# Transposing x on VectorE two pairs ahead, with a half Gram product in two passes

### What is the reference?

```python
z_l = h @ W_lang.T; z_g = h @ W_grav.T; v = h @ W_V.T
zn  = z_l / max(norm(z_l), EPS)
A_l = max(zn @ zn.T, 0) * not_eye
d2  = max(sq + sq.T - 2 * z_g @ z_g.T, 0)          # sq: row sums of z_g * z_g
A_g = exp(-d2 / (2 * sigma**2)) * not_eye
K_l = row_normalised(A_l * adj); K_g = row_normalised(A_g * adj)
K   = w * K_l + (1 - w) * K_g
x   = layernorm(h + (K @ v) @ W_O.T)
```

### Which lines change?

Rows of x for the next Gram no longer go through TensorE. The load fetches 32x32 blocks to their transposed places, and VectorE transposes within the blocks, in place. This is done for pair u + 2 in turn u. ScalarE and VectorE then split the result from SBUF.

The half Gram uses only the high part of x on its left side (two passes). What this leaves out is put into the projections, which multiply the low part of x by the whole of W rather than by its half. So the missing half of W is filled in once per layer, by turning blocks on TensorE (`mirror`, `mirrored`).

The first value block `v0` stands before the Gram in the turn, and the other items move. All loops are built with a hint on their branch back.

```diff
--- before.py
+++ after.py
...
+def hinted_loop(nc, engine, start, end):
+
+    return nc.Fori(start, end, engines=bass.OrderedEngineSet([engine.engine]), hint_back_edge=True)
+
...
+BLOCK = 32
+
+
+def pair_blocks(out, pair, b, quarter):
+
+    return out.rearrange("(g s) (i b) (t q a) -> g q b t (s i) a", s=b, b=BLOCK, q=P // BLOCK, a=BLOCK)[pair, quarter]
...
-        self.x_tr = sb("x_tr", [P, self.BATCHES * C // P, D])
...
+    def load_blocks(self, sp, pair):
+        for quarter in range(P // BLOCK):
+            rows = slice(BLOCK * quarter, BLOCK * (quarter + 1))
+            sp.dma_start(self.x_tr[rows].rearrange("p t (i a) -> p t i a", a=BLOCK),
+                         pair_blocks(self.out, pair, self.BATCHES, quarter)).then_inc(self.xtr_loaded, 16)
...
 
+
+MIRRORED = (((0, 1, 3), (1, 2, 4)), ((2, 3, 4), (3, 0, 1)))
+FREE_ROW = (3, 0, 0, 1)
+
...
-ATTEND = ("r0", "v0", "r1", "v1", "h0", "v2", "v3", "h1")
-FULL = ("t0", "t1", "t2", "r0", "t3", "v0", "r1", "v1", "h0", "v2", "v3", "h1",
-        "k0", "l0", "k1", "l2", "k2", "l1", "k3", "l3", "g0", "g2", "g1", "g3")
-TURNOVER = ("t0", "t1", "t2", "r0", "t3", "v0", "r1", "v1", "h0", "v2", "v3", "h1",
-            "a0", "a1", "a2", "a3", "b0", "b1", "b2", "b3",
-            "k0", "l0", "k1", "l2", "k2", "l1", "k3", "l3", "g0", "g2", "g1", "g3", "o0", "o1", "o2", "o3")
-SHORT = ATTEND + ("k0", "k1", "k2", "k3")
+OPENING = ("a0", "a1", "a2", "a3", "b0", "b1", "b2", "b3", "c0", "c1",
+           "l0", "l2", "l1", "l3", "d0", "d1", "g0", "g2", "g1", "g3")
+FULL = ("v0", "r0", "v1", "r1", "v2", "h0", "v3",
+        "k0", "l0", "h1", "k1", "l2", "k2", "l1", "k3", "l3", "g0", "g2", "g1", "g3")
+TURNOVER = ("v0", "r0", "v1", "r1", "v2", "h0", "v3", "a0", "a1", "a2", "a3", "b0", "b1", "b2", "b3",
+            "k0", "c0", "c1", "l0", "h1", "k1", "l2", "k2", "l1", "k3", "l3",
+            "o0", "o1", "o2", "o3", "d0", "d1", "g0", "g2", "g1", "g3")
+SHORT = ("v0", "r0", "v1", "r1", "v2", "h0", "v3", "k0", "h1", "k1", "k2", "k3")
...
             for layer in range(LAYERS):
-                with engine.Fori(layer * PAIRS // 2, (layer + 1) * PAIRS // 2 - 1) as two:
-                    turn(2 * two, 0, FULL, layer)
-                    turn(2 * two + 1, 1, FULL, layer)
-                turn((layer + 1) * PAIRS - 2, 0, FULL, layer)
-                turn((layer + 1) * PAIRS - 1, 1, TURNOVER if layer < LAYERS - 1 else SHORT, layer)
+                more = layer < LAYERS - 1
+                with hinted_loop(nc, engine, layer * PAIRS // 2, (layer + 1) * PAIRS // 2 - 1) as two:
+                    turn(2 * two, 0, FULL, layer, True)
+                    turn(2 * two + 1, 1, FULL, layer, True)
+                turn((layer + 1) * PAIRS - 2, 0, FULL, layer, more)
+                turn((layer + 1) * PAIRS - 1, 1, TURNOVER if more else SHORT, layer, more)
...
-            sp.wait_ge(ring_free, FIRST.filled("t3"))
-            sp.dma_start(x_tr[:], pair_rows(1)).then_inc(xtr_loaded, 16)
+            sp.wait_ge(xT_ready, ND)
+            operands.load_blocks(sp, 1)
             sp.wait_ge(ring_free, FIRST.filled("b3"))
...
                 if following is not None:
 
-                    sp.wait_ge(ring_free, order.filled("t3"))
-                    sp.dma_start(x_tr[:], pair_rows(following)).then_inc(xtr_loaded, 16)
+                    sp.wait_ge(xT_ready, ND * u + 2 * ND)
+                    operands.load_blocks(sp, following)
...
+                nc.scalar.activation(dst[:, LO, FREE_ROW[i], own], ring[:, bank, own], ACT.Copy).then_inc(hi_ready, 1)
...
+            def x_high(n, par, t):
+
+                act.wait_ge(xT_raw, ND * n + t + 1)
+                nc.scalar.activation(xT2[par][:, HI, t], x_tr[:, t], ACT.Copy).then_inc(xT_hi, 1)
...
+                def x_highs(*chunks):
+                    if ahead:
+                        for t in chunks:
+                            x_high(u + 2, par, t)
+
+                highs("v0")
                 halves_out(0, 0)
-                highs("t0")
                 halves_out(0, 1)
-                highs("t1", "t2")
                 halves_out(1, 0)
+                halves_out(1, 1)
                 exps(0)
-                highs("t3")
-                halves_out(1, 1)
-                highs("v0")
+                highs("v1")
                 exps(1)
-                highs("v1", "h0", "v2", "v3", "h1")
+                highs("v2", "h0", "v3")
                 if "a0" in names:
                     for name in ("a0", "a1", "a2", "a3", "b0", "b1", "b2", "b3"):
                         half_product_high(order, name)
-                highs("l0", "l2")
+                highs("l0", "h1", "l2")
                 normalise(0)
-                highs("l1", "l3", "g0")
+                highs("l1", "l3", "o0", "o1", "o2", "o3", "g0")
+                x_highs(0, 1)
+                highs("g2")
                 normalise(1)
-                highs("g2", "g1", "g3", "o0", "o1", "o2", "o3")
+                x_highs(2, 3)
+                highs("g1", "g3")
...
+            def mirrored(order, name):
+
+                dve.wait_ge(ring_full, order.filled(name))
+                bank, dst, at = order.bank(name), half2["cd".index(name[0])], 0
+                for k, lo, hi in MIRRORED[int(name[1])]:
+                    ins = nc.vector.tensor_copy(dst[:, HI, k, lo * P:hi * P], ring[:, bank, at:at + (hi - lo) * P])
+                    at += (hi - lo) * P
+                ins.then_inc(ring_free, 1)
...
+            def x_transposed(n, t):
+
+                dve.wait_ge(xtr_loaded, BLOCK_LOADS * n + BLOCK_LOADS)
+                nc.vector.transpose(x_tr[:, t], x_tr[:, t]).then_inc(xT_raw, 1)
+
+            def x_low(n, par, t):
+
+                dve.wait_ge(xT_hi, ND * n + t + 1)
+                nc.vector.tensor_tensor(xT2[par][:, LO, t], x_tr[:, t], xT2[par][:, HI, t].bitcast(F32),
+                                        ALU.subtract).then_inc(xT_ready, 1)
...
+                def x_transposes(*chunks):
+                    if ahead:
+                        for t in chunks:
+                            x_transposed(u + 2, t)
+
+                def x_lows(*chunks):
+                    if ahead:
+                        for t in chunks:
+                            x_low(u + 2, par, t)
+
+                lows("v0")
                 diagonals(0, 0)
-                lows("t0")
                 diagonals(0, 1)
                 squares(0)
-                lows("t1", "t2")
                 diagonals(1, 0)
-                cosines(0)
-                lows("t3")
-                gaussians(0)
                 diagonals(1, 1)
                 squares(1)
+                cosines(0)
+                gaussians(0)
                 normalisers(0)
                 combine(0)
-                lows("v0")
+                lows("v1")
                 cosines(1)
+                lows("v2", "h0")
                 gaussians(1)
                 normalisers(1)
                 combine(1)
-                lows("v1", "h0", "v2", "v3", "h1")
+                lows("v3")
                 if "a0" in names:
                     for name in ("a0", "a1", "a2", "a3", "b0", "b1", "b2", "b3"):
                         half_product_low(order, name)
                 residual(0)
-                lows("l0")
+                mirrors("c0", "c1")
+                lows("l0", "h1")
                 residual(1)
                 row_moments(0)
                 lows("l2")
@@ -1226,7 +1317,17 @@
                 lows("l1")
                 residual(3)
                 row_moments(1)
-                lows("l3", "g0", "g2", "g1", "g3", "o0", "o1", "o2", "o3")
+                lows("l3")
+                lows("o0", "o1", "o2", "o3")
+                mirrors("d0", "d1")
+                x_transposes(0, 1)
+                lows("g0")
+                x_transposes(2, 3)
+                lows("g2")
+                x_lows(0, 1)
+                lows("g1")
+                x_lows(2, 3)
...
-            def transpose_x(order, name):
-                bank, t = claim(order, name), int(name[1])
-                for i in range(BC):
-                    ins = nc.tensor.transpose(ring[:, bank, i * P:(i + 1) * P], x_tr[:, i, t * P:(t + 1) * P], ident[:])
-                ins.then_inc(ring_full, 1)
+            def mirror(order, *wanted):
+
+                for name in wanted:
+                    which = "cd".index(name[0])
+                    bank, src, at = claim(order, name, "ab"[which] + "3"), half2[which], 0
+                    for k, lo, hi in MIRRORED[int(name[1])]:
+                        for j in range(lo, hi):
+                            ins = nc.tensor.transpose(ring[:, bank, at:at + P],
+                                                      src[:, HI, j, k * P:(k + 1) * P].bitcast(F32), ident[:])
+                            at += P
+                    ins.then_inc(ring_full, 1)
...
-                    if which == 0 and order is FIRST:
-                        pe.wait_ge(xtr_loaded, 16)
```

(144 more changed lines are left out.)

### Where does the old version spend its time?

One profiled execution on the slowest core, in us unless ns is written; L12 is line 12 of the kernel. 1 busy time (PEld: TensorE's weight loads), 2 busy tenths in 40 slices (PEclk: granted clock), 3 DMA queues, 4 the chain that ended last, 5 costly groups with the idle time before them and its releaser, 6 DMA issues.

```text
span 2024.0 us, 33916 instructions
## 1 busy us (share of the span) xinstructions
PE 1976.0 (98%) x10560; PEld 1671.2 (83%) x10560; DVE 1361.4 (67%) x4168; ACT 930.8 (46%) x1898; POOL 469.6 (23%) x493
## 2 busy tenths in 40 slices
PE   6999999999999999999999999999999999999998
PEld 5888888886888888888888888788888888888886
DVE  6888888886566666666666665566666656666665
ACT  4777777775333343333333433333334334333333
POOL 4877878783000000000000000000000000000000
PEclk9999999999999999999999999999999999999999
DMA  2223333352311212112111121211121221121111
GB/s 85 105 101 117 104 114 104 114 189 87 104 63 62 73 68 81 68 62 83 62 62 62 64 71 54 104 63 63 62 73 62 74 82 62 63 82 63 62 42 63
DMA packets 82900, 161.04 MB, mean 80 GB/s; under 512 B 4203, under 2 KB 4971, under 8 KB 82828
## 3 DMA queue, kind: packets, MB, share of 16 engines
q1 hardware_dynamic: 82828, 160.26, 22.7%
HBM read 109.91 MB, written 50.33 MB: 79 GB/s over the span
## 4 chain that ended last, share of the span: by engine, by line
issue 70%; POOL 5%; POOLq 0%; ACT 0%; ACTq 0%
POOL l_rstd L945 2%; POOL l_rn L941 2%; POOL l_nmr L947 0%; POOLq L937 0%; POOLq L944 0%; POOLq L946 0%; POOLq L940 0%; ACT l_s L1008 0%; ACTq L775 0%; POOL l_expo L934 0%; POOL l_unread L936 0%; POOLq L113 0%
## 5 line engine op out<-in xcount | busy, mean ns | idle before, releaser
L1308 PE MATMUL wide<-l_uT,l_xT 128*128 128x512 f32 x1536 | 380.1, 397 | 0.0
L1248 PE MATMUL l_ring<-l_wvo,l_xT 128*128 128x512 f32 x1536 | 371.2, 394 | 0.0
L1248 PEld LDWEIGHTS l_ring<-l_wvo,l_xT 128*128 128x128 f32 x1536 | 283.8, 188 | 56.4
L1308 PEld LDWEIGHTS wide<-l_uT,l_xT 128*128 128x128 f32 x1536 | 281.6, 188 | 55.7 <-issue 0.5
L1048 DVE TENSOR_TENSOR l_uT<-l_ring,l_uT 128x512 fp32r<-128x512 f32 x256 | 177.0, 691 | 206.7 <-ACT l_uT L954 206.0
L954 ACT ACTIVATE l_uT<-l_ring 128x512 fp32r<-128x512 f32 x256 | 152.5, 596 | 329.7 <-PE l_ring L1248 329.7
L1248 PE MATMUL l_ring<-l_xT,l_wl 128*128 128x512 f32 x960 | 238.9, 390 | 0.0
L1248 PE MATMUL l_ring<-l_xT,l_wg 128*128 128x512 f32 x960 | 222.8, 389 | 0.0
L945 POOL TENSOR_TENSOR l_rstd<-l_ve,l_expo 128x2 f32<-128x2 f32 x64 | 44.1, 690 | 757.3 <-DVE l_nmean L1196 757.3
L1248 PEld LDWEIGHTS l_ring<-l_xT,l_wl 128*128 128x128 f32 x960 | 180.3, 188 | 38.3
L1248 PEld LDWEIGHTS l_ring<-l_xT,l_wg 128*128 128x128 f32 x960 | 180.2, 188 | 37.4
(11 more groups left out here) (139 smaller groups left out, 3016.4 us busy)
## 6 DMA issues: line engine op xcount, KB each, us to landing
l_x_tr<-out_x SPq DMA_DIRECT2D x32, 1024.0 KB, 5.4
l_x_res<-out_x SPq DMA_DIRECT2D x32, 1024.0 KB, 5.4
out_x<-l_s SPq DMA_DIRECT2D x64, 512.0 KB, 2.8
a_x_in<-in_x SPq DMA_DIRECT2D x32, 512.0 KB, 3.3
a_x_res<-in_x SPq DMA_DIRECT2D x32, 512.0 KB, 3.3
out_x<-a_yout SPq DMA_DIRECT2D x32, 512.0 KB, 2.8
l_stage_a<-in_wl SPq DMA_DIRECT2D x2, 1024.0 KB, 7.8
l_stage_b<-in_wg SPq DMA_DIRECT2D x2, 1024.0 KB, 10.9
```

Source lines behind the costliest of these rows:

```text
L1248: ins = nc.tensor.matmul(ring[:, bank], lhs(l, k), rhs(r, k), start=(n == 0), stop=(n == 3 * len(ks) - 1))
L1308: ins = nc.tensor.matmul(gram[:, i], xT2[par][:, l, k, i * P:(i + 1) * P], uT2[:, r, k, :, b * C:(b + 1) * C], start=(n == 0), stop=(n == ...
```

### What were the times without the change?

| | |
|---|---|
| median of three runs | 2026.19 us |
| the profiled execution | 2025.83 us, span 2024.0 us |
| TensorE matmuls busy | 1976.0 us, 98% |
| VectorE busy | 1361.4 us, 67% |
| ScalarE busy | 930.8 us, 46% |
| GpSimd busy | 469.6 us, 23% |
| DMA | 161.04 MB, 82900 packets |

### Did it help?

The edit saved 3.1% of the run time.

The changed kernel takes 1963.45 us (median of four, 1961.91 to 1964.84) against 2025.86 us before (2024.76 to 2027.81): ratio 0.9691, 95% interval 0.9674 to 0.9708. The forecast was 1955 us, 1938 to 1990. The span of the profiled execution went from 2024.0 to 1963.0 us.

What follows compares the result with a forecast made beforehand. TensorE was taken to bound the layers. From 2025.86 us, 75 us saved over 32 pairs and at most 2 us by hinted branches, against 2 us for mirrored blocks and 4 us for waits, gave 1955 us, range 1938 to 1990.

Steps and rivals of the forecast that it cites:

- what comes once: Outside the steady turns: 2 us for mirrored weight blocks, 4 us for new short waits, at most 2 us gained by hinted branches.
- That TensorE sets the pace and what leaves it leaves the end: In the layers: TensorE busy 939.85 of 940 us, so savings there shorten the run unless another engine or transfer becomes limit.
- The size of the turn: Each pair's turn in the layers, 45.83 us before: 2.35 us less TensorE time, 75 us over 32 pairs.
- the term for the turned blocks: Per pair, sixteen turned blocks of x leave TensorE, at 0.36 us for four: 1.44 us saved.
- The four matmuls fewer: Per pair, half Gram from 48 to 32 matmuls, projections from 60 to 72: four fewer, 0.91 us saved.
- The hinted branches: At the edges of loop turns: no gap seen there, so the hint gains at most 2 us.
- New short waits in the turn: The Gram finishes sooner, with VectorE's chains behind it: 4 us set aside for new short waits.
- VectorE has room: VectorE, busy 596 of 940 us in the layers, can take four more 512-column passes a pair, 2.8 us.
- The strongest way to slower: Load of x: 128 B packets cost 0.089 us like long ones, 56.6 us a pair, about 2370 us; slower overall 0.12.

### Why was the prediction right, and which terms were off?

The main cause: TensorE is busy without a gap in the layers (939.85 of 940 us before), and the change takes work off it. A turn fell from 45.83 to 43.08 us, some 85 us over the 31 turns outside the one between the layers. Another 3.4 us are slower turns of the second layer, most of them behind stops of VectorE, that are gone after the change. 27.3 us came back at the start, in the opening and between the layers, and the span fell by 61.0 us.

That the time came out within 9 us of the forecast is partly luck, as two misses pull opposite ways. All 32 turns were forecast to save 75 us and would save 88 at 2.75 us each, and the slower turns add 3.4. Against that, what comes once was put at 4 us net and came to 30: 6.2 at the start, 16.1 in the opening, 7.7 between the layers (a turn 5.0 us longer in place of 2.75 shorter), 0.2 in the last turn.

- **That TensorE sets the pace and what leaves it leaves the end: right.** With the three-pass Gram put back, and x still turned on VectorE, a turn took 43.99 us and the kernel 1974.15 us. So taking the turning of x off TensorE is worth 1.84 us a turn and the two passes 0.91 us.

- **The size of the turn, forecast 2.35 us less, measured 2.75: the term for the turned blocks was too small.** The forecast counted 1.44 us for sixteen blocks. They took 1.50 us, and each of the three groups slowed the twelve matmuls behind it from 2.72 to 2.84 us, 0.36 us more. The four matmuls fewer were as forecast, 4 x 0.227 = 0.91 us.

- **What comes once: this step failed in its size.** The forecast gave 2 us for the mirrored weight blocks and 4 us for new waits. Outside the steady turns 27 us came back, 16.1 of them in the opening. There TensorE waited 9.1 us for VectorE (3.07 for a bank, 1.87 and 4.19 for mirrored blocks), turned twelve blocks, did twelve more projection matmuls but no blocks of x, and lost some 4.6 us on slower matmuls behind two of the waits: at worst six took 2.72 us against 1.36, in a stretch with a granted clock of 0.79. The forecast counted the blocks and not that their copies have nothing to hide behind. With VectorE's work for x moved out of the way, and nothing else, the opening shrank from 49.40 to 41.86 us and the kernel took 1956.59 us. Without the two passes and the mirrored blocks it took 34.36 us. Between the layers waits of 2.0 and 1.8 us, twelve blocks and slower matmuls behind the second wait made the turn 5.0 us longer, although it too has lost the turning of x.

- **The start, 6.2 us, was not forecast at all, and it goes with the hint.** With the hint on the loops all four kernels profiled start the first weight product at 503.35 to 503.88 us. The changed kernel with plain loops starts it at 497.26, the kernel before at 497.24. Of the 6.2 us, 2.6 are a longer wait of TensorE (4.16 us against 1.52) behind a stop of VectorE of 3.4 us just behind the first loop, and 1.6 the slower matmuls behind that wait. The other 1.9 us were there before the loop's end. In part they go with the clock: from 20 to 40 us the granted clock was 0.78 here, 0.77 in another hinted kernel and 0.90 in both kernels with plain loops. But it was 0.92 in the other two hinted kernels, whose code is the same there, and they too were 0.8 and 1.6 us late at the loop's end. How much of the 1.9 us the hint causes stays open.

- **The hinted branches, forecast to bring at most 2 us: they brought nothing and cost some.** Without them a turn took the same 43.08 us and the kernel 1960.94 us, 2.5 us less, hardly more than the scatter; the profiled span was 4.8 us shorter. The forecast saw no gap at the edge of a turn. There was one: in the second layer of the kernel before, VectorE's stops at the start of a loop's round. They are gone after the change with and without the hint.

- **New short waits in the turn: none, because a value block stands first.** With it behind the Gram TensorE stopped for 0.86 us in nearly every turn (30 waits) for VectorE's last subtraction, and the kernel took 1995.58 us, 32 us more. The forecast saw that the new work lies just before the next Gram, but did not see that half of the gain hangs on this move.

- **VectorE has room: right.** Two transpositions of 512 columns took 1.29 us, 0.65 each, near the 0.689 us taken for them; its busy time in the layers rose from 596 to 671 of 940 us. The Trainium skill, VectorE: DVE Perf Modes, under The three transpose paths, says that VectorE transposes within 32x32 blocks only. The diff agrees, since the load has to put the blocks in place.

- **The strongest way to slower, short packets at the price of long ones: it did not happen.** The DMA share rose only from 22.7% to 28.5%. Before, a packet took 0.0888 us of an engine. After, 16,384 of those are replaced by 262,144 of 128 B: as an estimate, (0.285 x 1963 x 16 - 0.227 x 2024 x 16 + 16384 x 0.0888) / 262144 = 0.0117 us each, with the 2 KB packets taken as unchanged. That is about an eighth of a 2 KB packet's time. The load of x and the residual from 1071 to 1100 us give nearly the same: (0.326 x 29 x 16 - 512 x 0.0888) / 8272 = 0.0128 us. A load of x, 512 to an engine, is 6 us of DMA work against the 45.6 us of that fear. The Trainium skill, DMA: Bandwidth & Descriptors, under Why small descriptors are slow, names a fixed cost of some 3 cycles a packet beside one for each 32 B. As an estimate from it, 128 B would take 7/67 of the time of 2 KB, 0.009 us; the trace's 0.0117 us is near it and decides.

### What carries over to other kernels?

When the pace-setting engine has no gap, count the instructions that leave it by their steps in the timeline, and look also at the step of the instructions behind them. Then ask separately what happens once: a new dependence that hides in a full pipeline stands bare in the opening, where 6 us of wait were followed by 4.6 us lost at a lower clock. When another engine gets new work, move something independent in front of the consumer that waits for it; here 32 of the 62 us hung on that move. And look at the edges of loops in the trace: here a hint meant to help them cost time at the first loop's end.

### What did the runs show of the hardware?

- A 128 B packet of a load from HBM took some 0.012 us of a DMA engine (an estimate from the shares and packet counts), a 2 KB packet 0.089 us. That is about twice as much per byte, so 1 MB in 128 B runs was cheap: it was issued at 1071.70 us, had landed by about 1082 and was needed at 1106.16.
- A group of turned 128x128 float32 blocks cost TensorE 0.12 us on the twelve matmuls behind it, beyond its own 0.09 to 0.10 us a block.
- VectorE transposed 128x512 float32 within 32x32 blocks, in place, in 0.65 us.
- After waits of TensorE of 4.2 us, 512-column matmuls took up to 0.45 us a step instead of 0.227, as at 1.2 in place of 2.4 GHz. The length of a wait alone does not tell it: with VectorE's order in the opening changed, six took 1.48 us after a wait of 1.82 us, hardly more than 1.36, but behind the wait of 1.87 us, with either order, six took 2.3 to 2.5 us.
- The hint on the branch back made no turn shorter, and in all four hinted kernels VectorE stopped some 3.4 us just behind the last round of the first loop. With plain loops it did not.
- In the kernel before, VectorE stopped 4.0 to 4.6 us in six rounds of the second layer's loop, and each time the turn took 0.24 to 0.85 us longer. In the changed kernel neither form of loop has this stop.
